# Scores of two examples in two row tiles, masks by TensorE, and the mixture behind the values, in a feed-forward stage

**Trace summary.** One profiled execution on the slowest core, in us unless ns is written; L12 is line 12 of the kernel. 1 busy time (PEld: TensorE's weight loads), 2 busy tenths in 40 slices (PEclk: granted clock), 3 DMA queues, 4 the chain that ended last, 5 costly groups with the idle time before them and its releaser, 6 DMA issues.

```text
span 621.4 us, 18542 instructions
## 1 busy us (share of the span) xinstructions
PE 573.5 (92%) x5359; PEld 461.7 (74%) x5359; DVE 509.9 (82%) x1618; ACT 508.1 (82%) x1547; POOL 326.2 (53%) x561
## 2 busy tenths in 40 slices
PE   5998679799999999999999989999999999999985
PEld 2654334577777777777777878888888888888874
DVE  1689878899899999998977788888888888888663
ACT  2889735888888888888889569889888888888883
POOL 2336874877677777777779343333333333333220
PEclk9999856999999999999999999999999999999999
DMA  4530000111111111111111000000000000000011
GB/s 122 122 81 17 5 2 1 14 15 16 14 13 13 13 13 13 13 14 13 13 15 15 12 0 14 26 27 26 28 25 25 23 22 25 25 25 26 26 32 39
DMA packets 71230, 15.24 MB, mean 25 GB/s; under 512 B 61535, under 2 KB 70884, under 8 KB 71176
## 3 DMA queue, kind: packets, MB, share of 16 engines
q1 hardware_dynamic: 70618, 14.49, 11.3%
q10 hardware_dynamic: 558, 0.14, 0.1%
HBM read 5.21 MB, written 6.14 MB: 18 GB/s over the span
## 4 chain that ended last, share of the span: by engine, by line
PE 64%; DVE 8%; ACT 8%; issue 4%; DMA 1%; POOL 1%; SPq 0%; ACTq 0%; DVEq 0%; POOLq 0%
PE bank L989 8%; PE bank L1386 8%; PE bank L1359 5%; PE bank L1331 5%; PE bank L873 5%; PE bank L977 4%; PE bank L1372 4%; PE bank L1400 3%; PE bank L881 3%; PE bank L1401 3%; PE bank L1346 3%; PE bank L933 2%; PE bank L888 2%; PE bank L1310 2%; ACT sq L1046 2%
## 5 line engine op out<-in xcount | busy, mean ns | idle before, releaser
L1187 POOL TENSOR_TENSOR kl<-kf,kh 125x768 f16<-125x768 f32 x64 | 105.2, 1643 | 9.4 <-POOL kh L1181 0.3
L1005 ACT ACTIVATE kf<-bank,ln 125x384 f32<-125x384 f32 x128 | 74.5, 583 | 22.3 <-PE bank L881 22.3
L1181 POOL CAST kh<-kf 125x768 f16<-125x768 f32 x64 | 52.8, 824 | 38.9 <-ACT kf L1005 23.3
L1449 ACT ACTIVATE f_prob<-bank,f_nmax 125x125 f32<-125x125 f32 x192 | 67.5, 362 | 4.6 <-DVE f_nmax L1532 3.9
L1660 POOL TENSOR_TENSOR f_rstd<-f_vare,neg_half 125x1 f32<-125x1 f32 x64 | 37.3, 583 | 64.2 <-DVE f_vare L1536 63.6
L1062 DVE TENSOR_REDUCE mx_all<-bank 125x384 f32 (+1 forms) x128 | 67.5, 549 | 3.7 <-PE bank L873 2.0
L989 PE MATMUL bank<-w_vo,rnT 84*125 84x192 f32 x256 | 58.0, 349 | 10.0 <-ACT rnT L1050 8.5
L1062 DVE TENSOR_REDUCE mxk<-bank 125x6 f32<-125x384 f32 x128 | 65.0, 548 | 1.0 <-PE bank L873 0.8
L989 PEld LDWEIGHTS bank<-w_vo,rnT 84*125 84x125 f32 x256 | 39.6, 187 | 22.8 <-ACT sq L1046 13.3
L873 PE MATMUL bank<-w_q,ysT_all 84*125 84x384 bf16 x128 | 45.0, 357 | 2.5 <-DVE mxk L1062 1.6
L1500 DVE TENSOR_TENSOR h_all<-bank,h_all 125x192 f32 (+1 forms) x64 | 22.7, 354 | 27.9 <-PE bank L1401 27.7
(11 more groups left out here) (244 smaller groups left out, 2107.3 us busy)
## 6 DMA issues: line engine op xcount, KB each, us to landing
out<-h_all SPq DMA_DIRECT2D x64, 93.8 KB
xg<-in_x SPq DMA_DIRECT2D x16, 195.3 KB
cbd<-csqz SPq DMA_DIRECT2D x128, 24.0 KB, 1.9
f_w<-in_f_w SPq DMA_DIRECT2D x1, 304.0 KB
f_w<-in_f_w SPq DMA_DIRECT2D x2, 152.0 KB
wqk_a<-in_wq SPq DMA_DIRECT2D x1, 144.0 KB
wqk_a<-in_wk SPq DMA_DIRECT2D x1, 144.0 KB
wv_a<-in_wv SPq DMA_DIRECT2D x1, 144.0 KB
```

What stands on the lines that cost most here:

```text
L1005: nc.scalar.activation(kf[u % 2][:, half * HALF:(half + 1) * HALF], B_X[half][0:S, 0:HALF], ACT.Exp, bias=ln4[0:S, :]).then_inc(a["ek"], 1)
L1181: nc.gpsimd.tensor_copy(kh[(j - KQ) % 2][0:S, :], kf[(j - KQ) % 2][:, :]).then_inc(g["kh"], 1)
L1187: nc.gpsimd.tensor_tensor(kl[(j - KQ) % 2][0:S, :], kf[(j - KQ) % 2][:, :], kh[(j - KQ) % 2][0:S, :], ALU.subtract).then_inc(g["kl"], 1)
L1449: last = nc.scalar.activation(prob[u][:, e, 0:S], B_S[u][0:S, e * S:(e + 1) * S], ACT.Exp, bias=nmax[u][:, e:e + 1], accum_out=prob[u][:, ...
```

**Starting point.**

- median of 3 runs: 623.48 us
- profiled execution: its time, and its span: 623.15 us, 621.4 us
- busy in the span: TensorE, weight loads, VectorE, ScalarE, GpSimd: 573.5, 461.7, 509.9, 508.1, 326.2 us
- share of TensorE in the chain that ended last: 64%
- mask copy on ScalarE, 125x375, in 450 to 500 us: 509 ns
- output bias matmul, 192 bf16 columns: start to next start: 474.31 to 474.39 us

**Computes.**

```python
qk = x @ Wqk + bqk                      # q and k of three experts, 64 wide each
for e in range(E):                      # E = 3
    qe, ke, ve = q[:, :, e], k[:, :, e], x @ Wv[e] + bv[e]
    if e == 0:   qe = conv3(qe) + conv_b            # depthwise, along the tokens
    elif e == 1: ke, ve = concat(ke, glob), concat(ve, glob)   # masked for all 125 rows
    att = einsum('btd,bsd->bts', qe, ke) * scale
    att = softmax(where(s > t, -inf, att))
    ys.append(att @ ve)
w_e = softmax of the two largest gates, 0 for the third
out = (stack(ys) * w_e).reshape(B, T, C) @ Wp + bp
```

**Change tried.**

- **Scores.** They are computed for two examples at once, in even steps. Each score matmul now runs over 64 partitions, rows 0 to 63 or 64 to 127, in alternating order. Bank 0 takes what stands on the lower rows and bank 1 what stands on the upper ones: expert 0 and expert 1 of both examples, and expert 2 of the first and of the second. Query and key of expert 2 are stored on lower rows for even examples and on upper rows for odd ones, with four activations where there were two.
- **Masks.** TensorE writes them for each pair, by a bf16 matmul with the identity into either bank; ScalarE's mask copies go.
- **Order.** On TensorE the scores move behind the zT transposes and ahead of the values, the mixture behind the values. On ScalarE the mixture's copy comes behind the copies of the values; in even steps values and transposed probabilities are copied ahead of the exponential. VectorE takes both maxima of a pair in even steps.
- **Ring.** The odd examples' values have 8 places instead of 4.

```diff
-    k2 = [sb(f"f_k2{i}", [128, G, S]) for i in range(2)]
-    veven, vodd = sb("f_veven", [SP, 8, DIM]), sb("f_vodd", [SP, 4, DIM])
+    k2 = [sb(f"f_k2{i}", [128, G // 2, S]) for i in range(2)]
+    veven, vodd = sb("f_veven", [SP, 8, DIM]), sb("f_vodd", [SP, 8, DIM])
...
 # TensorE, step1 (before: in step, for every example)
-            if there(b, BATCH):
+            if (j - SC) % 2 == 0 and there(b, BATCH):
...
-                    pe.wait_ge(a["mask"], b - 1)
-                for e, (ql, kr) in enumerate([(q0c[u], k01[u]), (q1[u], k01[u]), (qk2[u], k2[u])]):
-                    last = nc.tensor.matmul(B_S[(j - SC) % 2][0:S, e * S:(e + 1) * S], ql[:, s, :], kr[:, s, :], start=False, stop=(e == NE - 1),
-                                            skip_group_check=True)
+                    pe.wait_ge(a["exp"], b)
+                for x in B_S:
+                    nc.tensor.matmul(x[0:S, 0:NE * S], identb[0:S, 0:S], causalb[:, :, :].rearrange("p e s -> p (e s)"),
+                                     start=True, stop=False, skip_group_check=True)
+                for n, x, operands in ((0, s, ((q0c, k01), (q1, k01))), (1, s + 1, ((q0c, k01), (q1, k01))),
+                                       (2, s // 2, ((q2, k2), (q2, k2)))):
+                    for w, (q, k) in enumerate(operands):
+                        rows = slice(HD * w, HD * (w + 1))
+                        last = nc.tensor.matmul(B_S[w][0:S, n * S:(n + 1) * S], q[u][rows, x, :], k[u][rows, x, :],
+                                                start=False, stop=(n == 2), skip_group_check=True)
                 last.then_inc(p["score"], 1)
+            # the values (VS) follow here, then the mixture (MX), which stood ahead of them
...
 # ScalarE, step
+            if (j - SC) % 2 == 0:
+                values(t, j, i)
+                turned(t, j, i)
+            # exponentials of one example, with act.wait_ge(d["nmax"], b + 2) in even steps
+            if (j - SC) % 2:
+                values(t, j, i)
             # the mixture's copy (stood ahead of the exponentials)
+            if (j - SC) % 2:
+                turned(t, j, i)
...
-                nc.scalar.activation(B_S[(j - SC) % 2][0:S, 0:NE * S], causalb[:, :, :].rearrange("p e s -> p (e s)"),
-                                     ACT.Copy).then_inc(a["mask"], 1)
...
 # VectorE, step1: behind the variance, in even steps
+                for w in range(2):
+                    nc.vector.reduce_max(nmax[w][:, :], B_S[w][0:S, 0:NE * S].rearrange("p (n s) -> p n s", n=NE), AX, negate=True)\
+                        .then_inc(d["nmax"], 1)
```

More of the change, by code:

```diff
@@ L1228, in ffn_late_tiles @@
     q0 = [sb(f"f_q0{i}", [HD, G, S + 2]) for i in range(2)]
-    k2 = [sb(f"f_k2{i}", [128, G, S]) for i in range(2)]
-    veven, vodd = sb("f_veven", [SP, 8, DIM]), sb("f_vodd", [SP, 4, DIM])
+    k2 = [sb(f"f_k2{i}", [128, G // 2, S]) for i in range(2)]
+    veven, vodd = sb("f_veven", [SP, 8, DIM]), sb("f_vodd", [SP, 8, DIM])
     k01 = [sb(f"f_k01{i}", [128, G, S]) for i in range(2)]
-    qk2 = [sb(f"f_qk2{i}", [128, G, S]) for i in range(2)]
+    q2 = [sb(f"f_q2{i}", [128, G // 2, S]) for i in range(2)]
     top = [sb(f"f_top{i}", [S, G, NE]) for i in range(2)]
@@ L1236, in ffn_late_tiles @@
     mixT = [sb(f"f_mixT{i}", [128, 3, S]) for i in range(2)]
-    return dict(q0=q0, k2=k2, veven=veven, vodd=vodd, k01=k01, qk2=qk2, prob=prob, probT=probT, gprod=gprod, mixT=mixT, top=top)
+    return dict(q0=q0, k2=k2, veven=veven, vodd=vodd, k01=k01, q2=q2, prob=prob, probT=probT, gprod=gprod, mixT=mixT, top=top)
 def ffn(nc, tiles, sem, bank, out, v):
@@ L1254, in ffn @@
         tiles[n] for n in ("stats", "mv", "vare", "rstd", "z", "zTh", "zTl", "hid", "gprod", "logit"))
-    q0, q0c, q1, k01, qk2, k2, nmax, prob, probT = (
-        tiles[n] for n in ("q0", "q0c", "q1", "k01", "qk2", "k2", "nmax", "prob", "probT"))
+    q0, q0c, q1, k01, q2, k2, nmax, prob, probT = (
+        tiles[n] for n in ("q0", "q0c", "q1", "k01", "q2", "k2", "nmax", "prob", "probT"))
     rden, mixw, mixT, lmax, lexp, lsum, lrec, gate, gexp = (
@@ L1281, in value @@
     def value(k):
-        return vodd[:, k % 8 // 2, :] if k % 2 else veven[:, k % 16 // 2, :]
+        return (vodd if k % 2 else veven)[:, k % 16 // 2, :]
     def col(x):
@@ L1287, in sync @@
     def sync(sp):
-        for dst, n in ((veven, 8), (vodd, 4)):
-            src = bv[:, 0:DIM].rearrange("a (b n) -> a b n", b=1).broadcast_to([1, n, DIM])
+        for dst in (veven, vodd):
+            src = bv[:, 0:DIM].rearrange("a (b n) -> a b n", b=1).broadcast_to([1, 8, DIM])
             sp.dma_start(dst[S:SP, :, :], src).then_inc(bv_in, 16)
@@ L1312, in step, with step1 @@
                 last.then_inc(p["zT"], 1)
+        def step1(t, j, i):
             b = t - SC
-            if there(b, BATCH):
+            if (j - SC) % 2 == 0 and there(b, BATCH):
                 u, s = (j - SC) % 8 // 4, (j - SC) % 4
-                first = isinstance(b, int) and b < 2
                 if opening(b):
@@ L1322, in step @@
                     pe.wait_ge(d["conv"], 3 * groups(i, j, SC) + 3)
[L1323 to L1326, removed]
-                                     start=True, stop=False, skip_group_check=True)
-                else:
-                    pe.wait_ge(a["mask"], b - 1)
-                for e, (ql, kr) in enumerate([(q0c[u], k01[u]), (q1[u], k01[u]), (qk2[u], k2[u])]):
-                    last = nc.tensor.matmul(B_S[(j - SC) % 2][0:S, e * S:(e + 1) * S], ql[:, s, :], kr[:, s, :], start=False, stop=(e == NE - 1),
-                                            skip_group_check=True)
@@ L1333, in step @@
-                last.then_inc(p["score"], 1)
-        def step1(t, j, i):
+                if opening(b):
+                    pe.wait_ge(att_d["rn"], BATCH // 2)
+                else:
+                    pe.wait_ge(a["exp"], b)
+                for x in B_S:
+                    nc.tensor.matmul(x[0:S, 0:NE * S], identb[0:S, 0:S], causalb[:, :, :].rearrange("p e s -> p (e s)"),
+                                     start=True, stop=False, skip_group_check=True)
+                for n, x, operands in ((0, s, ((q0c, k01), (q1, k01))), (1, s + 1, ((q0c, k01), (q1, k01))),
[4 more added lines that the diff above has]
+                                                start=False, stop=(n == 2), skip_group_check=True)
@@ new lines, in step1 @@
+                last.then_inc(p["score"], 1)
+            b = t - VS
+            if there(b, BATCH):
+                u, s = (j - VS) % 8 // 4, (j - VS) % 4
+                if opening(b):
+                    pe.wait_ge(att_d["max"], 4 * BATCH)
+                if due(b):
+                    pe.wait_ge(a["hid"], b)
+                for k, (x, w, r) in enumerate(PASSES):
+                    nc.tensor.matmul(B_V[0:S, 0:DIM + NH], zpart(x, u, s)[:, 0:S], w[:, r, 2 * DIM:FW],
+                                     start=(k == 0), stop=(k == len(PASSES) - 1), skip_group_check=True)
+                nc.tensor.matmul(B_V[0:S, DIM:DIM + NH], onesb[:, 0:S], f_bparts[:, DIM:DIM + NH], start=False, stop=True,
+                                 skip_group_check=True).then_inc(p["v"], 1)
@@ L1350, in step1 @@
                     .then_inc(p["mix"], 1)
[L1351 to L1362, removed]
         def step2(t, j, i):
@@ L1404, in scalar, with values, turned @@
     def scalar(act):
+        def values(t, j, i):
+            b = t - VS
+            if there(b, BATCH):
+                u, s = (j - VS) % 8 // 4, (j - VS) % 4
+                act.wait_ge(p["v"], b + 1)
+                nc.scalar.activation(value(j - VS)[0:S, :], B_V[0:S, 0:DIM], ACT.Copy).then_inc(a["v"], 1)
+                nc.scalar.activation(hid[u][:, s, 0:NH], B_V[0:S, DIM:DIM + NH], ACT.Relu).then_inc(a["hid"], 1)
+        def turned(t, j, i):
+            b = t - PT
+            if there(b, BATCH):
+                act.wait_ge(p["probT"], b + 1)
+                nc.scalar.activation(probT[(j - PT) % 2][:, :, :], B_PT[0:SP, 0:NE * S].rearrange("p (e s) -> p e s", e=NE),
+                                     ACT.Copy).then_inc(a["probT"], 1)
         def step(t, j, i):
@@ L1429, in step @@
                 else:
[L1430 to L1434, removed]
+                    for odd, rows in ((0, slice(0, HD)), (1, slice(HD, 128))):
+                        nc.scalar.activation(q2[u][rows, :, :], src[0:HD, odd::2], ACT.Identity, bias=f_bqs[0:HD, 2:3], scale=SCALE)
+                        last = nc.scalar.activation(k2[u][rows, :, :], src[HD:128, odd::2], ACT.Identity, bias=f_bqk[HD:128, 2:3])
+                    last.then_inc(a["tile"], 1)
+            b = t - LG - 2
+            if (j - LG - 2) % 4 == 0 and there(b, BATCH):
+                act.wait_ge(g["shift"], groups(i, j, LG + 2) + 1)
+                nc.scalar.activation(gexp[:, :, :], gexp[:, :, :], ACT.Exp).then_inc(a["gexp"], 1)
+            if (j - SC) % 2 == 0:
+                values(t, j, i)
+                turned(t, j, i)
```

(23 more changed lines are left out.)

**After the run.** Run time went up by 0.95%.

The changed kernel takes 629.43 us (627.13 to 632.96); the kernel before, measured beside it, 622.85 us. The ratio is 1.0095, with a 95% interval of 1.0074 to 1.0115: slower, where 617 us was forecast.

A forecast was written before the change was run, and what follows sets the result against it. TensorE's stream was taken as the bound: scores and masks 1.26 us against 1.3, plus a removed wait of about 0.17, together 0.2 us per pair, 6.5 us over 32 pairs, giving 617 us, range 606 to 633.

The forecast's parts named there:

- Tiled scores and masks cost 1.26 us per pair instead of 1.3: TensorE, per pair: 0.65 us score stream, 0.3 tiled mode, 0.31 mask matmuls, against 1.3 for six old score matmuls.
- The rival in which row tiles run one after the other: TensorE's scores still take 1.3 us, masks and mode on top: 0.44 us per pair, 637 us; slower by over 1%: 0.23.
- The hidden wait of 0.17 us: TensorE waits about 0.17 us before the transposes in the step without mixture, for weighted probabilities; the change should remove it.
- TensorE's own stream decides: Feed-forward stage: TensorE, busy 49.91 of 50 us, about 8.1 us per pair, sets the time.
- the other step has the mixture, so the wait should go: TensorE: scores ahead of one step's transposes and the mixture in the other step remove the wait of about 0.17 us.
- Mask copies on ScalarE buy nothing by themselves: ScalarE has 5 us to spare in 50, so taking the mask copies from it gains nothing by itself.

**Why the prediction was wrong.**

**The main cause.** The change shortened TensorE's stream and lost more than that to two new waits, both set by the order of ScalarE's queue, and to a longer stop at the loop's start. Away from loop starts a pair of examples took 8.10 us against 8.01 before, where TensorE alone needs 7.80. In one of two pairs the output matmul waits for the copy of the mixture, which stands behind an exponential on ScalarE: with that copy put ahead of the exponential this step fell from 3.95 to 3.49 us. In the other pair the mixture overwrites the bank that VectorE's output addition still reads. That addition comes late, since the exponential that VectorE waits for stands behind two copies on ScalarE: it starts at 474.63, though its maxima are ready at 473.80. With the mixture's copy put ahead and one of VectorE's two maxima left out, putting the exponential ahead of its two copies took this step from 3.9 to 3.72 us and the kernel from 623.81 to 619.69 us, 9.7 us less than the changed kernel. Of the 6.6 us by which the changed kernel is slower than the one before, the pairs away from loop starts make 1.9 and the two loop starts 2.2; the rest lies where the pipeline fills and drains, and no run took it apart. Of the 12.4 us by which the forecast was missed, 0.3 us of waits in each of 21 pairs make some 6, by an estimate from these steps.

That VectorE, with the work of two examples in one step, is too slow for them is not shown. In the changed kernel it idles 0.23 us for the exponential in that place. In the runs with the mixture's copy ahead it was late, but there one of its small products took 0.68 us instead of 0.15 beside a product on GpSimd. With both of ScalarE's moves the kernel took 628.74 us and gained nothing; with a maximum left out as well, 0.45 us, it took 619.69. Both maxima without that meeting were not run. By an estimate from the traces they would do as well, since the changed kernel's VectorE ends its score step's work 4.48 us into the pair, and that of the fastest kernel 4.55.

**Tiled scores and masks cost 1.26 us per pair instead of 1.3: right.** They took 1.26 us, against 1.33 us measured for the old scores (0.75 us in the step with the mixture and 0.58 in the one without). The tiles start 0.01 us apart, and the first matmul behind the mixture's tiles starts 0.20 us after their last, where they follow each other within 0.11. This agrees with the Trainium skill, TensorEngine Tiling (Array Packing), Key Properties: different tiles run in parallel, and a change of the tiling mode drains the engine. The rival in which row tiles run one after the other did not happen.

**The hidden wait of 0.17 us, ahead of the transposes in the step without the mixture, goes: right in its own step, wrong as a sum.** The step with the scores, at 4.18 us in every changed kernel away from loop starts, has none. TensorE's need fell to 7.8 us per pair, 0.2 less than a pair took before, as forecast.

**"TensorE's own stream decides", and "the other step has the mixture, so the wait should go": this is the step that failed.** The sum counted TensorE's own work and put the waits for ScalarE and VectorE, in the new order, at nothing. In the changed kernel the steps with the mixture took 3.95 and 3.9 us where TensorE alone needs 3.49 and 3.72: 0.32 us of waits per pair. The first lost 0.46 us to the mixture's copy, the second some 0.18 to the output addition. In the kernel before, scores stood ahead of the mixture, which started 0.96 us into its step, and the addition ended 0.67 us in; in the changed kernel the mixture could start 0.87 us in, and the addition ends 1.00 us in. With the copy alone put first the first step lost its wait, but the other rose to 4.1 us, as VectorE's product met GpSimd's, and the time was 628.55 us.

**Mask copies on ScalarE buy nothing by themselves: not tested alone.** ScalarE's busy time fell from 178.5 to 162.6 us in 200 without a gain. But to have time to spare on ScalarE did not keep its order from deciding: both new waits come from there.

**Left out of the sum: the loop's start.** A pair with a loop start took 1.1 us more than before, twice, 2.2 us in all. VectorE stops there for 1.76 us instead of 1.13, and TensorE waits 0.85 us instead of 0.27. This stayed in the fastest kernel (619.69 us), whose other steps have neither new wait; its cause is open. The Trainium skill, Runtime: NRT & Kernel Launch, Instruction fetch mechanics, says that a taken branch can force a fetch of instructions before execution goes on; from 443 to 450 us, around one stop, the DMA queue for instructions moved three packets, but no run here shows whether that is what VectorE waits for.

**What to carry to other kernels.**

When work of two items is gathered in one step of a software pipeline, the order of every in-order queue behind it counts anew: follow each result of the step through these queues to the matmul that waits for it. Here a copy stood behind an exponential, and an exponential behind two copies. A stream that is 99% busy hides how little slack its helpers have: here 0.2 us saved per pair on TensorE met 0.3 us of new waits. An edit that removes one wait is judged by the time of the whole, and its trace is searched for instructions that became longer: a moved instruction can bring together two on other engines that had not met before.

**What was not expected of the hardware.**

GpSimd's product for the gates took 0.96 us before, and 1.29 us after (medians of 16), where it meets VectorE's convolution. The timeline of the kernel after:

```profile
420.10 0.73 DVE L1573 SCALAR_TENSOR_TENSOR f_q0c<-f_q,f_cw,f_q0c 64x500 f32<-64x500 f32 x1
420.32 1.33 POOL L1609 TENSOR_TENSOR f_gprod<-f_hid,f_wg 125x396 f32<-125x396 f32 x1 [0.35 <-DVE f_z L1558]
```

The convolution keeps its 0.73 us and the product, begun 0.22 us later, is stretched; elsewhere, where the product began first, a convolution took up to 1.43 us. With the mixture's copy put first the two no longer met from 400 to 560 us, and both had their old durations (0.96 and 0.73 us at most). But the product then met VectorE's small product of gate and reciprocal, which took up to 0.68 us instead of 0.15 and ended with it. This agrees with the Trainium skill, SBUF — State Buffer, Who interferes with whom: a VectorE instruction with two inputs in SBUF contends with a GpSimd instruction that reads SBUF.
